# Layer 0's retention block: x normalised one batch earlier and turned ahead of the widenings, other places for three small steps

### Which function is being tuned?

```python
mod = (silu(c) @ wmod)            # -> sa, ca, ga, sb, cb, gb, per batch and feature
h0  = layernorm(x) * (1 + ca) + sa
sig = sigmoid(h0 @ W_ret + b_ret)
ret[t] = 0.5 * sig[t] + 0.5 * ret[t-1]            # along the 512 tokens
h1  = layernorm(h0 + ret) * ln1_scale + ln1_bias
y   = layernorm(h1 + gelu(h1 @ W1 + b1) @ W2 + b2) * ln2_scale + ln2_bias
x   = x + ga * y
h'  = layernorm(x) * (1 + cb) + sb                # goes on to a router and experts
logits = h' @ gate_w
```

### What was edited?

The normalised x gets a buffer of its own, `xn_x`, which x and the new x' share (`xn_next` goes). x of batch b+2 is normalised in iteration b, ahead of `normalise_1(b+1)`; its statistics are taken after `average_and_sum(b+1)`. `x_by_feature(b+1)` stands at the head of TensorE's iteration, ahead of all widenings, and waits for `h1_done`, since ScalarE must have read h1 out of `tp_ps`. The eight widenings follow without anything between them, then `retention(b+1)`, `next_by_feature(b-1)` (now into `tp_ps`), narrow 0, `route(b-1)`, `sum_by_token(b+1)` and the rest as before. ScalarE does the two modulations into `h` ahead of the first gelu and each of the two into the head of h0 behind one of the first two gelu pairs; `tail` goes behind the sigmoids. `rest_h0` goes from GpSimd to VectorE, between `rest_hidden` 0 and 1; `update_x` goes ahead of `rest_hidden` 0, `moments_next` between 1 and 2, `normalise_next` between 3 and 4. `gate_tables(b)` stands at the end of GpSimd's iteration and waits for `n1_done`, the end of `normalise_1(b+1)`. VectorE's and GpSimd's hardware loops run over 1 to 5, and iteration 6 is written apart.

```diff
@@ -324,7 +324,7 @@
         norm_2, norm_next = Norm(c, ctx, "norm_2", eps[:]), Norm(c, ctx, "norm_next", eps[:])
-        xn, xn_next = sb("xn", [P, NT, D]), sb("xn_next", [P, NT, D])
+        xn, xn_x = sb("xn", [P, NT, D]), sb("xn_x", [P, NT, D])
         h, h_next = sb("h", [P, KC, S]), sb("h_next", [P, KC, S])
...
@@ -374,13 +374,8 @@
-                def rest_h0(b):
-                    pool.wait_ge(h0_done, b + 1)
-                    nc.gpsimd.tensor_tensor(h0_parts[:, REST], h[:], h0_parts[:, HEAD].bitcast(F32),
-                                            ALU.subtract).then_inc(h0_split, 1)
-
-                def gate_tables(b):
-
+                def gate_tables(b, after):
+                    pool.wait_ge(n1_done, after)
                     pool.wait_ge(c.start, 1)
...
@@ -392,24 +387,26 @@
+                def iteration(b, first=False, x_left=True):
+                    if not first:
+                        norm_2.invert(pool, b - 1)
+                        norm_next.invert(pool, b - 1)
+                        keep_hT(b - 1)
+                    if x_left:
+                        norm_x.invert(pool, b + 2)
+                    norm_1.invert(pool, b + 1)
+                    gate_tables(b, b + 2)
+
                 norm_x.invert(pool, 0)
-                rest_h0(0)
+                norm_x.invert(pool, 1)
                 norm_1.invert(pool, 0)
-                norm_x.invert(pool, 1)
-                rest_h0(1)
-                gate_tables(0)
-                norm_1.invert(pool, 1)
-                with pool.Fori(1, B - 1) as b:
-                    norm_2.invert(pool, b - 1)
-                    norm_x.invert(pool, b + 1)
-                    norm_next.invert(pool, b - 1)
-                    rest_h0(b + 1)
-                    gate_tables(b)
-                    keep_hT(b - 1)
-                    norm_1.invert(pool, b + 1)
+                iteration(0, first=True)
+                with pool.Fori(1, B - 2) as b:
+                    iteration(b)
+                iteration(B - 2, x_left=False)
                 norm_2.invert(pool, B - 2)
                 norm_next.invert(pool, B - 2)
-                gate_tables(B - 1)
+                gate_tables(B - 1, B)
                 keep_hT(B - 2)
...
@@ -417,9 +414,11 @@
             def _(pe):
-                def x_by_feature(b):
+                def x_by_feature(b, first=False):
                     pe.wait_ge(xn_done, b + 1)
-                    transposes(nc.tensor, c, tp_ps, xn).then_inc(xT_done, 1)
+                    if not first:
+                        pe.wait_ge(h1_done, b)
+                    transposes(nc.tensor, c, tp_ps, xn_x).then_inc(xT_done, 1)
...
@@ -473,7 +472,7 @@
                     pe.wait_ge(next_done, b + 1)
-                    transposes(nc.tensor, c, ret_ps, xn_next).then_inc(nextT_done, 1)
+                    transposes(nc.tensor, c, tp_ps, xn_x).then_inc(nextT_done, 1)
...
@@ -484,20 +483,16 @@
                 def iteration(b, first=False, final=False):
-                    widen(b, range(0, 4))
                     if not final:
                         x_by_feature(b + 1)
-                    widen(b, range(4, 7))
+                    widen(b, range(MC))
+                    if not final:
+                        retention(b + 1)
                     if not first:
                         next_by_feature(b - 1)
-                    widen(b, range(7, MC))
-                    if not final:
-                        if not first:
-                            pe.wait_ge(next_h_done, b)
-                        retention(b + 1)
+                    narrow(b, 0)
                     if not first:
                         route(b - 1)
-                    narrow(b, 0)
                     if not final:
...
@@ -511,7 +506,7 @@
                 pe.wait_ge(b_out_head, 2)
-                x_by_feature(0)
+                x_by_feature(0, first=True)
                 retention(0)
...
@@ -519,20 +514,18 @@
                 iteration(B - 1, final=True)
+                pe.wait_ge(logits_kept, B - 1)
                 next_by_feature(B - 1)
...
             def _(act):
-                def modulate_x(b):
-                    act.wait_ge(c.start, 1)
-                    act.wait_ge(xT_done, b + 1)
-                    for to in (h, h0_parts[:, HEAD]):
-                        for k in range(KC):
-                            last = nc.scalar.activation(to[:, k, :], tp_ps[:, k, :], ACT.Identity,
-                                                        bias=c.mod[:, 0, SA, k, bass.ds(b, 1)],
-                                                        scale=c.mod[:, 0, CA, k, bass.ds(b, 1)])
-                    last.then_inc(h0_done, 1)
+                def modulate_x(b, to, *ks):
+                    for k in ks:
+                        act.wait_ge(c.start, 1)
+                        nc.scalar.activation(to[:, k, :], tp_ps[:, k, :], ACT.Identity,
+                                             bias=c.mod[:, 0, SA, k, bass.ds(b, 1)],
+                                             scale=c.mod[:, 0, CA, k, bass.ds(b, 1)]).then_inc(h0_done, 1)
...
@@ -564,27 +557,34 @@
                     for k in range(KC):
-                        last = nc.scalar.activation(h_next[:, k, :], ret_ps[:, k, :], ACT.Identity,
+                        last = nc.scalar.activation(h_next[:, k, :], tp_ps[:, k, :], ACT.Identity,
                                                     bias=c.mod[:, 0, SB, k, bass.ds(b, 1)], scale=c.mod[:, 0, CB, k, bass.ds(b, 1)])
...
                 def iteration(b, first=False, final=False):
-                    gelu(b, range(0, 4))
                     if not final:
-                        modulate_x(b + 1)
-                    gelu(b, range(4, 7))
+                        act.wait_ge(xT_done, b + 2)
+                        act.wait_ge(h1_split, b + 1)
+                        modulate_x(b + 1, h, 0, 1)
+                    for k in range(KC):
+                        gelu(b, (k,))
+                        if not final:
+                            modulate_x(b + 1, h0_parts[:, HEAD], k)
+                    gelu(b, range(KC, MC))
+                    if not final:
+                        sigmoids(b + 1)
                     if not first:
                         tail(b - 1)
-                    gelu(b, range(7, MC))
                     if not final:
-                        sigmoids(b + 1)
                         scale_h1(b + 1)
...
                 act.wait_ge(tables_loaded, N_TABLES)
-                modulate_x(0)
+                act.wait_ge(xT_done, 1)
+                modulate_x(0, h, 0, 1)
+                modulate_x(0, h0_parts[:, HEAD], 0, 1)
                 sigmoids(0)
...
@@ -603,8 +603,15 @@
-                def normalise_x(b):
-                    norm_x.apply(dve, b, xn, x_tile(b), xn_done)
+                def normalise_x(b, after=None):
+                    if after is not None:
+                        dve.wait_ge(nextT_done, after)
+                    norm_x.apply(dve, b, xn_x, x_tile(b), xn_done)
+
+                def rest_h0(b):
+                    dve.wait_ge(h0_done, 2 * KC * (b + 1))
+                    nc.vector.tensor_tensor(h0_parts[:, REST], h[:], h0_parts[:, HEAD].bitcast(F32),
+                                            ALU.subtract).then_inc(h0_split, 1)
...
@@ -618,10 +625,12 @@
-                def normalise_1(b):
+                def moments_1(b):
                     dve.wait_ge(sumT_done, b + 1)
...
                     norm_1.aggregate(dve, b)
+
+                def normalise_1(b):
                     norm_1.apply(dve, b, xn, lambda t: rows_of(ret_ps, t), n1_done)
...
@@ -666,8 +675,9 @@
-                def normalise_next(b):
-                    norm_next.apply(dve, b, xn_next, x_tile(b), next_done)
+                def normalise_next(b, x_made):
+                    dve.wait_ge(xT_done, x_made)
+                    norm_next.apply(dve, b, xn_x, x_tile(b), next_done)
...
@@ -675,29 +685,30 @@
-                def iteration(b, first=False, final=False):
+                def iteration(b, first=False, final=False, x_left=True):
                     if not first:
                         moments_2(b - 1, (2, 3))
-                    if not final:
-                        moments_x(b + 1)
+                        update_x(b - 1)
                     rest_hidden(b, (0,))
                     if not final:
-                        normalise_x(b + 1)
+                        rest_h0(b + 1)
                     rest_hidden(b, (1,))
                     if not first:
-                        update_x(b - 1)
+                        moments_next(b - 1)
                     rest_hidden(b, (2, 3))
                     if not first:
-                        moments_next(b - 1)
-                    rest_hidden(b, (4,))
-                    if not first:
-                        normalise_next(b - 1)
-                    rest_hidden(b, range(5, MC))
```

(19 more changed lines are left out.)

### What does the profiler show before the change?

The page is one execution under the profiler, slowest core; times in us unless marked ns, Lnnn a source line. Parts: engine busy times, 40 slices in busy tenths (PEclk is TensorE's granted clock), DMA queues, the critical chain, the costliest instruction groups (busy, mean ns, idle before and its releaser), DMA issues. The chain is left out here.

```text
span 1799.1 us, 28556 instructions
## 1 busy us (share of the span) xinstructions
PE 1517.7 (84%) x10248; PEld 1174.4 (65%) x10248; DVE 1116.4 (62%) x2098; ACT 890.8 (50%) x1085; POOL 453.4 (25%) x430
## 2 busy tenths in 40 slices
PE   3688888885899995689989999885897999999996
PEld 2566777674688885334434444324687999999985
DVE  2566666644587876455456636633555777777767
ACT  2444444431455453155555555561434777777742
POOL 1222222212200001112112211201373333333324
PEclk7789999986799997699999999996798999999999
DMA  6000000003000000910000000001224989888954
GB/s 211 1 1 0 0 0 0 0 1 105 25 1 0 0 0 11 319 44 1 1 2 1 1 2 1 1 1 59 81 106 149 236 233 234 232 234 228 236 137 140
DMA packets 69050, 136.39 MB, mean 76 GB/s; under 512 B 8777, under 2 KB 39282, under 8 KB 68466
## 3 DMA queue, kind: packets, MB, share of 16 engines
q1 hardware_dynamic: 54674, 116.50, 21.0%
q0 software_dynamic: 14304, 18.92, 5.7%
HBM read 97.22 MB, written 38.17 MB: 75 GB/s over the span
## 5 line engine op out<-in xcount | busy, mean ns | idle before, releaser
L1454 ACT ACTIVATE at_wide<-at_sc_ps 128x2048 f32<-128x2048 f32 x128 | 240.5, 1879 | 201.5 <-PE at_sc_ps L1321 201.0
L1887 POOL DMA_INDIRECT sums<-e_space,e_row_ids x78 | 121.1, 1553 | 248.1 <-ACT e_space L2063 236.2
L49 PE MATMUL e_gate_ps<-e_h_parts,e_w 128*128 128x256 f32 (+1 forms) x1128 | 177.4, 305 | 6.5 <-DVE e_h_parts L2125 3.7
L1321 PE MATMUL at_sc_ps<-at_qT,at_kT 32*128 32x512 f32 x1024 | 148.4, 649 | 40.8 <-ACT at_wide L1454 35.3
L2120 DVE TENSOR_TENSOR e_w<-e_raw,e_w 128x1024 fp32r<-128x1024 f32 x123 | 147.1, 1223 | 45.8 <-ACT e_w L2011 45.8
L49 PE MATMUL e_up_ps<-e_h_parts,e_w 128*128 128x256 f32 (+1 forms) x1128 | 175.5, 303 | 0.0
L49 PEld LDWEIGHTS e_gate_ps<-e_h_parts,e_w 128*128 128x128 f32 x1128 | 155.6, 194 | 15.1 <-DVE e_h_parts L2125 4.1
L49 PEld LDWEIGHTS e_up_ps<-e_h_parts,e_w 128*128 128x128 f32 x1128 | 155.6, 193 | 7.8
L1335 PE MATMUL at_o_ps<-at_wide,at_v_ones 128*32 128x512 f32 x1024 | 138.9, 615 | 1.3 <-ACT at_wide L1454 1.3
L49 PE MATMUL in_ps<-h_parts,w_in 128*128 128x512 f32 x384 | 108.6, 433 | 23.9 <-DVE h_parts L629 13.9
L1972 PE MATMUL e_down_ps<-e_w,e_hidden 128*128 128x256 f32 x936 | 127.8, 286 | 1.0 <-DVE e_hidden L2169 1.0
(11 more groups left out here) (272 smaller groups left out, 2706.3 us busy)
## 6 DMA issues: line engine op xcount, KB each, us to landing
e_raw<-in_experts SPq DMA_DIRECT2D x123, 512.0 KB, 4.5
slots<-at_empty SPq DMA_DIRECT2D x39, 265.0 KB, 8.0
e_space<-slots SPq DMA_DIRECT2D x39, 265.0 KB, 3.4
sums<-at_empty SPq DMA_DIRECT2D x17, 256.0 KB, 6.0
x<-in_L_attn_x SPq DMA_DIRECT2D x8, 512.0 KB, 7.8
gate<-gates SPq DMA_DIRECT2D x4, 1024.0 KB, 7.3
e_space<-sums SPq DMA_DIRECT2D x8, 512.0 KB, 4.8
out<-x SPq DMA_DIRECT2D x7, 512.0 KB, 3.2
```

Source lines behind the costliest of these rows:

```text
L49: last = pe.matmul(out, left(i), right(j), start=n == 0, stop=n == len(steps) - 1)
L1321: last = nc.tensor.matmul(sc_ps[:, m, :], kT[strip, par, quad % 2, quad // 2, k * P:(k + 1) * P], qT[strip, par, quad // 2, :], start=True ...
L1454: nc.scalar.activation(wide[:, u % 2, :], sc_ps[:].rearrange("p n s -> p (n s)"), ACT.Sigmoid, scale=float(HD) ** -0.5).then_inc(sig_done, 1)
L1887: pool.indirect_dma_start(c.sums_dram[:, :], bass.IndirectOffsetOnAxis(ap=row_ids[:, j % 2, t:t + 1], axis=0), y[:, j % 2, t, :], None, co ...
```

### How fast was the old version?

| | |
|---|---|
| median of 3 runs | 1794.86 us (1794.47 to 1801.96) |
| profiled execution | 1801.15 us, span 1799.1 us |
| mean granted TensorE clock over the span | 0.921 |
| busy share of the span: TensorE, weight loads, VectorE, ScalarE, GpSimd | 84%, 65%, 62%, 50%, 25% |
| retention block: ahead of the first widening, iterations 0, 1 to 6, last, end | 0 to 65, 65 to 103, 103 to 372, 372 to 412, 412 to 430 us |

### What happened to the run time?

The kernel now needs 3.5% less time.

The changed kernel takes 1735.95 us (median of 4 runs, 1735.47 to 1737.59) against 1797.09 for the kernel before (4 runs, 1794.47 to 1801.96): a ratio of 0.9651, 95% interval 0.9638 to 0.9665. The profiled execution took 1735.47 us, span 1733.7. Forecast were 1728 us and a range of 1716 to 1752.

A forecast was written before the change was run, and what follows sets the result against it. TensorE was taken to carry the retention loop, with some 9 us of holes an iteration. Savings of 57 (six iterations) + 3.6 (iteration 0) + 7.6 (last) = 68 us gave 1733 or 1727; 1728 us was taken, range 1716 to 1752.

The forecast's parts named there:

- The iteration: Retention loop, iterations 1 to 6: 35.36 us each against 44.89, 9.5 less; 57 us over six.
- rival A: Retention loop: slack too small, another chain sets the iteration; costs 2 to 5 us an iteration, middle 1750; chance 0.13.
- The last iteration: Last iteration of the retention part: 32 us against 39.67, 7.6 less (6 to 10).
- Iteration 0 and the way to it: Prologue and iteration 0 of the retention part: 3.6 us less (2.5 to 4.5).
- B: Chain of h1: VectorE and GpSimd hold each other up; at most 2.5 us an iteration, 1745; chance 0.07.
- C: Retention loop: granted clock falls within the new schedule, iteration 52 us, 50 more over seven, 1845; chance 0.03.
- D: TensorE's wait for x' only moves from the widenings to after retention; about 1795; chance 0.03.
- GpSimd's hold-up: GpSimd's work beside `normalise_next` and two `rest_hidden` costs VectorE 2.8 + 2.2 us, on the path.
- the 2.2 us that two `rest_hidden` lost: VectorE after `normalise_next`: two `rest_hidden` take 3.44 us instead of 1.29 beside GpSimd's addition to x, on the path.

The follow-up runs named there:

- the two traces compared above: One trace of the changed kernel, and the first with its last batch's gate rows moved behind `keep_hT`; first mixture 233.9 and 230.2 us.

### Why was the prediction right, and where it was off?

*The iteration.* 35.36 us were forecast, 35.40 measured, and not by errors that cancel. Its terms hold one by one: widenings 13.0 (13.06), retention 2.79 (2.79), turning x' 0.85 (0.80), narrow 0 3.49 (3.51), route 1.70 (1.70). So do the times at which inputs are ready: x' at 12.4 (217.75, 13.1 after 204.66, where TensorE wants it at 15.85), the last `rest_hidden` at 15.0 (15.5), the sum at 20.0 to 21.0 (225.66, 21.0, with `keep_hT` costing 0.84 of the 1.0 allowed), sum_by_token at 21.85 (21.86), the normalised sum at 28.2 to 29.6 (28.35). Nothing was late but for pauses of 0.1 to 0.4 us, so rival A has no place, though its slacks were as small as said: the runs with route ahead of narrow 0 and with x' ahead of widening 7 show that a step put 1.4 to 1.8 us too early costs at least that.

*The last iteration* is the term that was mis-sized: 7.6 forecast, 5.36 measured. The times of the waits were right (narrow 0 at 16.5 after the first widening, forecast 16.5), but I let the work behind them run at full speed. It didn't: the turning took 1.82 us instead of 1.03, which the wait for `hidden` covered, and narrow 0 took 5.6 instead of 3.5 (327.42 to 333.00). These 2.1 us are nearly the whole miss. Iteration 0 and the way to it gave 4.0 (first widening of iteration 1 at 98.52, before 102.56), forecast 3.6.

*The sum.* 6 x 9.48 + 4.0 + 5.4 = 66.3; the block ends 66.0 earlier (370.65 against 436.64) and the profiled executions differ by 65.7 (1801.15 to 1735.47). Forecast were 68. The larger part of the 8 us by which 1728 was short is the step from the profiled execution to the median: that execution lay 4 to 6 us above the median of before, that of after 0.5 below its own. Taken from the profiled execution, 68 us give the prediction's 1733, against 1735.47.

*Rivals.* B: GpSimd's inversion beside `normalise_x` cost VectorE 0.25 us of waiting (231.11), `rest_h1` nothing. The gate rows' addition ended at 237.18, 1.6 us before `rest_h1` began, so what the two would cost each other was not tested. C: the clock in the loop was 1.00, with the short pauses between widenings that the rival needed. D: no wait moved behind retention; the run with that move alone shows what D would be like: two waits, of 2.77 and 2.01 us, in place of one of 6.09.

*What I had wrong in the reason.* The prediction set out GpSimd's hold-up as the cause of the late x'. It is one of two causes that overlap: taken away alone 3.6 us, the new order alone 8.9 (44.88 to 36.02), both 9.5. In the new order x' is made early enough for the hold-up not to matter: with it, x' is ready 14.8 us after the first widening (222.55 - 207.79), against 19.1 in the kernel before (212.56 - 193.49).

The prediction also put the 2.2 us that two `rest_hidden` lost on the path. In the kernel before they were not on it: behind them VectorE waited for ScalarE, and narrow 0 (221.26) began without a wait.

```profile
218.27 0.69 DVE L635 TENSOR_TENSOR hidden<-g,hidden 128x512 fp32r<-128x512 f32 x1 [2.34 <-ACT hidden L558]
```

### What carries over to other kernels?

Here the waits of the busiest engine went when it was given its work in the order in which things become ready; then a slow producer cost 0.6 us an iteration instead of 3.6, as the run with GpSimd's work put back shows. Lay out, for each step on that engine, when its input is ready and when the engine comes: for the loop of the changed kernel these lists held to within a microsecond. A step placed before its input costs at least the difference, and moves must be tried together: one move alone handed 4.8 of the 6.1 us of waiting to the next steps.

### What did the runs show of the hardware?

How long TensorE idled did not alone tell whether it went back to 1.2 GHz. Behind a wait of 3.3 us (GpSimd's part alone) the same eight transposes took 1.09 us in iteration 3, at a granted clock of 1.00, and 1.97 in iteration 5, at 0.50. Behind 1.8 us (route first) the iteration was slowed in the first and not from the third on. Behind 2.77 us (x' behind retention alone) the products ran at full speed, behind 1.95 in the last iteration of the changed kernel at half. In that same place a wait of 1.99 us with route first was followed by the transposes in 1.09 us.

Nor did the clock always fall within the wait. In iteration 1 with route first it was 1.00 for the first microsecond of route, 0.58 over 119.4 to 120.8, and 0.50 from there to 124.5: it fell while TensorE worked.

And the start of the first mixture ran at 0.50 for 10 to 12 us in nine traces and for 3 to 4 in four. Between the two traces compared above that changes the stage by 3.7 us, with the same instructions in it.
